# A four-layer attention kernel on eight cores: softmax and activation results worked on in PSUM, f32 products of layer 1 and of the keys and values turned into three f16 products, new orders on every engine

### Which function is being tuned?

```python
# L0
mp = ctx @ W_mem.T
attn = softmax(x @ mp.T / 16);  mc = attn @ mp
gate = sigmoid(concat[x, mc] @ W_gate.T + b_gate)
x = rmsnorm(x + gate * mc) * norm_w
# L1: vm selects per token one of two experts, "v" or "l"
y = rmsnorm(x) * ln_in_w
q, k, v = split(where(vm, y @ v_qkv, y @ l_qkv))        # 16 heads of 16, rotary on q and k
x = x + where(vm, causal(q, k, v) @ v_dense, causal(q, k, v) @ l_dense)
cq = (rmsnorm(x) * w2) @ cq_w;  ck, cv = split(ctx @ ckv_w)   # 16 heads of 8
x = x + softmax(cq ck / sqrt(8)) cv @ cdense_w
m = rmsnorm(x) * w3
x = x + where(vm, (silu(m @ v_gate) * (m @ v_up)) @ v_down, the same with l_)
# L2 and L3
q = (layernorm(x) * g + b) @ Wq;  k, v = split(ctx @ Wkv)     # 16 heads of 64
x = x + tanh(attn_gate) * (softmax(mask(q k / 8)) v) @ Wo
x = x + tanh(ff_gate) * gelu((layernorm(x) * g2 + b2) @ W1) @ W2
```

### What was edited?

- Layer 1's q, k and v, all keys and values of n = 2 and 3, and the cross scores of layer 1 become three f16 products of high and low parts. For this the q/k/v weights (6 chunks, split number 4) and the key/value weights (4 chunks for each n) are split as well, high parts by ACT, low parts by DVE or POOL, and the context too.
- Results stay in PSUM: exp is written back to its bank, the shift and the scaling of the softmax read and write PSUM, GELU and the scaled rows of the norms too; the low part is subtracted from PSUM. The score scale moves into the copy of q, the negated maximum comes out of the reduction itself (`negate=True`).
- Work moves from DVE to ACT: the normalised rows of layers 2 and 3 (`m_rows`), the high parts of y, of x3T and of the gated products (`m_y`, `l1_x3T`, `l1_h`). The expert masks are applied to rows before the transposes, which doubles these transposes in layer 1.
- Weight columns are reordered on the host so that heads lie in halves of the partitions; zero-padded keys and values (`km`, `vm`) and POOL's `m_keys` and `m_values` go away. POOL adds eps through a 257th column, and computes one more column of statistics (`nb`).
- Loads: the key/value weights of n = 3 are loaded with the first ones, into wB; the rest of w2 follows when the splits of the key/value weights are done, w3 as space of layer 1's weights comes free.
- Bank uses and the orders on PE, ACT, DVE and POOL are new throughout.

The core of the diff; `...` marks what is left out:

```diff
...
-            parts[1:1] = [(wB, "w2", WM_PARTS[0], s_wm[0][0])]
-            for to, src, (a, z), done in parts:
-                sp.dma_start(to[:, a:z], A[src][:, a:z]).then_inc(done, 16)
-
+            parts = [(wA[:, a:z], A["w1"][:, a:z], done) for (a, z), done in zip(W1_PARTS, s_w1)]
+            a, z = WM_PARTS[0]
+            parts[1:1] = [(WKV[2], A["w2"][:, a:z], s_wm[0][0])]
+            parts[3:3] = [(WKV[3], A["w3"][:, a:z], s_wm[1][0])]
+            for to, src, done in parts:
+                sp.dma_start(to, src).then_inc(done, 16)
+
+            sp.wait_ge(s_kv[2], KV_CHUNKS)
+            sp.wait_ge(s_kv[3], KV_CHUNKS)
+            for i in (1, 3, 4):
+                a, z = WM_PARTS[i]
...
-            sp.dma_start(WKV[:, a:z], A["w3"][:, a:z]).then_inc(s_wm[1][0], 16)
-            for (a, z), done in zip(WM_PARTS[1:], s_wm[0][1:]):
-                sp.dma_start(wB[:, a:z], A["w2"][:, a:z]).then_inc(done, 16)
-
-            for g in range(NT):
-                n, v, _, _ = counts["down", g]
-                sp.wait_ge(filled[n], v)
-            for (a, z), done in zip(WM_PARTS[1:], s_wm[1][1:]):
+            a, z = WM_PARTS[2]
+            sp.dma_start(wB[:, a:z], A["w2"][:, a:z]).then_inc(s_wm[0][2], 16)
+
+            for uses, (a, z), done in zip((("qk0", "qk1", "v"), ("gu0",), ("gu1",), ("gu2",)), WM_PARTS[1:], s_wm[1][1:]):
+                for use in uses:
+                    for g in range(NT):
+                        n, v, _, _ = counts[use, g]
+                        sp.wait_ge(filled[n], v)
...
+            def mm3(out_ap, terms, start=True, stop=True):
+
+                return mm(out_ap, [t for (ah, al), (bh, bl) in terms for t in ((ah, bl), (ah, bh), (al, bh))], start, stop)
...
             def l1_qk(g, part):
 
                 ps, done = fill(pe, f"qk{part}", g)
-                pe.wait_ge(s_w1[1], 16)
+                pe.wait_ge(s_split[4], QKV_CHUNKS)
                 read(pe, "xT", g)
-                w = lambda i, k: wA[:, W1_QKV + (i * KD + k) * 3 * D + (1 - part) * D:][:, 0:D]
-                mm(ps[:, 0:D], [(t[g][:, k, :], w(i, k)) for i, t in enumerate((yv, yl)) for k in range(KD)]).then_inc(done, 1)
+                at = lambda i, k: (i * KD + k) * 3 * D + (1 - part) * D
+                mm3(ps[:, 0:D], [([yq16[g][:, l, i, k, :] for l in range(2)], split_weight(4, at(i, k), D))
+                                 for i in range(2) for k in range(KD)]).then_inc(done, 1)
...
+            def l1_cs(g):
+                ps, done = [None] * NC, [None] * NC
+                for c in range(NC):
+                    ps[c], done[c] = fill(pe, f"c{c}", g)
+                pe.wait_ge(s1[g]["ckeys"], 1)
                 read(pe, "cq", g)
-                for b in range(NB):
-                    last = nc.tensor.matmul(ps[of_sequence(b), :], qT[g][:, 0, of_sequence(b)],
-                                            K1[g][:, c, b].rearrange("p h s -> p (h s)"), start=True, stop=True)
-                last.then_inc(done, 1)
+                for n, (l, m) in enumerate(((0, 1), (0, 0), (1, 0))):
+                    for b in range(NB):
+                        for c in range(NC):
+                            own = of_sequence(c)
+                            last = nc.tensor.matmul(ps[c][of_sequence(b), :], qc16[g][own, l, of_sequence(b)],
+                                                    Kc[g][own, m, b].rearrange("p h s -> p (h s)"), start=n == 0, stop=n == 2)
+                            if n == 2 and b == NB - 1:
+                                last.then_inc(done[c], 1)
...
+            def context(g):
+                pe.wait_ge(s_ctx[g][0], 1)
+                pe.wait_ge(s_ctx[g][1], 1)
+
             def m_k(n, g, c):
                 ps, done = fill(pe, f"k{c}.{n}", g)
-                pe.wait_ge(s_wm[n - 2][0], 16)
+                context(g)
+                pe.wait_ge(s_kv[n], KV_CHUNKS // 2)
                 for i in range(4):
                     f = WM_K + (4 * c + i) * P
-                    last = mm(ps[:, i * P:(i + 1) * P], [(WKV[:, f:f + P], cT[g])])
+                    last = mm3(ps[:, i * P:(i + 1) * P], [(kv_weight(n, f, P), [c16[g][:, l, :] for l in range(2)])])
                 last.then_inc(done, 1)
...
+            def kv_high(n, i):
+                act.wait_ge(s_wm[n - 2][0], 16)
+                copy(kv_parts(n, i)[0], WKV[n][:, i * CHUNK:(i + 1) * CHUNK]).then_inc(s_kv_high[n], 1)
...
                                                     accum_out=mx[c][g][:, 1, h:h + 1])
-                    last.then_inc(done, 1)
+                    last.then_inc(a["exp"], 1)
                 else:
-                    read(act, use, g)
-                    nc.scalar.activation(e[c][g][:], e[c][g][:], ACT.Exp, scale=scale).then_inc(a[g]["exp"], 1)
+                    act.wait_ge(a["row"], row_step(name, c, layer, "shift"))
+                    nc.scalar.activation(ps[:], ps[:], ACT.Exp).then_inc(a["exp"], 1)
...
-                        last = copy(KM[g][own, c * NJ:(c + 1) * NJ, :, a, :], ps[own, :].rearrange("p (r b s) -> p r b s", b=NB, s=S))
-                else:
-                    last = copy(K4[g][:, c * NJ * P:(c + 1) * NJ * P], ps[:])
-                last.then_inc(done, 1)
+                copy(KMt[n][g][:, c * NJ:(c + 1) * NJ].rearrange("p r b s -> p (r b s)"), ps[:]).then_inc(done, 1)
...
+            def m_rows(n, g, i):
+                act.wait_ge(sM[g]["nb"], 2 * (n - 2) + i + 1)
+                nc.scalar.activation(xn[g][:, 0:D], x[g], ACT.Identity, scale=stats[g][:, 9:10], bias=stats[g][:, 10:11]).then_inc(sM[g]["xn"], 1)
+
+            def m_y(use, n, g, at):
+                act.wait_ge(sM[g]["y"], at)
+                ps, _ = full(act, use, g)
+                copy(ym16[g][:, 0].rearrange("p k t -> p (k t)"), ps[:, 0:D]).then_inc(sM[g]["yhi"], 1)
...
+            def kv_low(n, i):
+                high, low = kv_parts(n, i)
+                dve.wait_ge(s_kv_high[n], i + 1)
+                nc.vector.tensor_tensor(low, WKV[n][:, i * CHUNK:(i + 1) * CHUNK], high, ALU.subtract).then_inc(s_kv[n], 1)
...
-            def shift(name, use, g, c, layer, scale):
-                a = att[name]
+                ps, done = full(dve, "kT", g)
+                dve.wait_ge(s_load["cst"], 16)
+                spread_keys(nc.vector, K1[g].rearrange("p c b h s -> p (c b) h s"), ps[:, 0:D].rearrange("p (n s) -> p n s", s=S),
+                            cst[:, C_HS:C_HS + HQ], [P, NC * NB, HQ, S]).then_inc(done, 1)
+
+            def shift(name, use, g, c, layer):
+                a = att[name][g][c]
+                ps, _ = full(dve, use, g)
+                nc.vector.tensor_reduce(mx[c][g][:, 0, :], heads(ps[:]), AX.X, ALU.max, negate=True).then_inc(a["row"], 1)
+                if c not in BY_HEAD[name]:
+                    dve.wait_ge(a["row"], row_step(name, c, layer, "max"))
+                    nc.vector.tensor_tensor(heads(ps[:]), heads(ps[:]), mx[c][g][:, 0, :].unsqueeze(2).broadcast_to([P, HH, S]),
+                                            ALU.add).then_inc(a["row"], 1)
+
+            def normalise(name, use, g, c, layer):
+                a = att[name][g][c]
+                dve.wait_ge(a["exp"], layer + 1)
                 ps, done = full(dve, use, g)
-                nc.vector.tensor_reduce(mx[c][g][:, 0, :], heads(ps[:]), AX.X, ALU.max).then_inc(a[g]["max"], 1)
-                dve.wait_ge(a[g]["max"], layer * NC + c + 1)
-                if c in BY_HEAD[name]:
-                    nc.vector.tensor_scalar(mx[c][g][:, 2, :], mx[c][g][:, 0, :], -scale, None, ALU.mult).then_inc(a[g]["shift"], 1)
-                else:
-                    nc.vector.tensor_tensor(heads(e[c][g][:]), heads(ps[:]), mx[c][g][:, 0, :].unsqueeze(2).broadcast_to([P, NH // NC, S]),
-                                            ALU.subtract).then_inc(done, 1)
-
-            def normalise(name, use, g, c, layer):
-                a = att[name]
-                if c in BY_HEAD[name]:
-                    read(dve, use, g)
-                else:
-                    dve.wait_ge(a[g]["exp"], count_of(name, c, layer, False))
-                    nc.vector.tensor_reduce(mx[c][g][:, 1, :], heads(e[c][g][:]), AX.X, ALU.add).then_inc(a[g]["sum"], 1)
-                    dve.wait_ge(a[g]["sum"], count_of(name, c, layer, False))
-                nc.vector.reciprocal(mx[c][g][:, 0, :], mx[c][g][:, 1, :]).then_inc(a[g]["rinv"], 1)
-                dve.wait_ge(a[g]["rinv"], layer * NC + c + 1)
-                nc.vector.tensor_tensor(heads(e[c][g][:]), heads(e[c][g][:]), mx[c][g][:, 0, :].unsqueeze(2).broadcast_to([P, NH // NC, S]),
-                                        ALU.mult).then_inc(a[g]["p"], 1)
+                if c not in BY_HEAD[name]:
+                    nc.vector.tensor_reduce(mx[c][g][:, 1, :], heads(ps[:]), AX.X, ALU.add).then_inc(a["row"], 1)
+                    dve.wait_ge(a["row"], row_step(name, c, layer, "sum"))
```

(187 more changed lines are left out.)

962 lines of the change are left out of this document (487 added, 475 removed), and 49 rows, old and new, of the table BANK_USES.

### Where does the old version spend its time?

How to read it: one execution, slowest core, us unless ns; L and a number is a source line. 1 busy time by engine, 2 the same in 40 slices (tenths; PEclk the granted TensorE clock), 3 DMA queues, 4 the chain that set the end, 5 groups by cost and what they waited for, 6 DMA issues and landing times.

```text
span 208.9 us, 4593 instructions; the slowest of 8 cores (204.8 to 208.9 us)
## 1 busy us (share of the span) xinstructions
PE 170.0 (81%) x1772; PEld 130.5 (62%) x1772; DVE 139.0 (67%) x281; ACT 114.5 (55%) x342; POOL 110.4 (53%) x104
## 2 busy tenths in 40 slices
PE   0999988969797962899599978887659699889694
PEld 0778866535284530897198766675548488677693
DVE  0053389798887838837775779858784878847641
ACT  2327794268489996667301129664354346783440
POOL 8900367947797469678910149978653663001100
PEclk9999999987999999589999999999988889999999
DMA  6999996000999200000000199400000000000001
GB/s 118 293 338 322 346 343 222 0 0 2 293 285 345 88 0 0 0 3 3 0 0 5 24 300 309 177 3 2 0 0 3 0 3 0 3 0 3 0 3 50
DMA packets 4052, 20.30 MB, mean 97 GB/s; under 512 B 576, under 2 KB 1472, under 8 KB 2112
## 3 DMA queue, kind: packets, MB, share of 16 engines
q1 hardware_dynamic: 4032, 20.02, 30.0%
HBM read 19.75 MB, written 0.26 MB: 96 GB/s over the span
## 4 chain that ended last, share of the span: by engine, by line
PE 43%; DVE 25%; ACT 16%; DMA 5%; issue 5%; POOL 4%; SPq 0%; POOLq 0%; ACTq 0%; DVEq 0%
PE bank_C L363 11%; PE bank_A L363 9%; PE bank_D L363 9%; PE bank_B L363 8%; ACT e L918 5%; DMA wB<-in_w 3%; DVE e L1334 3%; ACT wA L848 3%; DMA cst<-in_constants 2%; DVE pT L1398 2%; POOL stats L1584 2%; ACT km L848 2%; DVE y L1411 2%; DVE k L1371 1%; DVE mx L1316 1%
## 5 line engine op out<-in xcount | busy, mean ns | idle before, releaser
L1620 POOL TENSOR_TENSOR wA<-wA 128x512 f16<-128x512 f32 x34 | 41.6, 1237 | 14.5 <-DVE wA L1394 9.6
L1584 POOL TENSOR_TENSOR stats<-stats,neghalf 128x1 f32<-128x1 f32 x16 | 9.0, 565 | 43.1 <-DVE stats L1204 42.5
L1620 POOL TENSOR_TENSOR wB<-wB 128x512 f16<-128x512 f32 x16 | 19.3, 1234 | 3.2 <-ACT wB L848 3.2
L1394 DVE CAST wA<-wA 128x512 f16<-128x512 f32 x18 | 13.2, 762 | 2.8 <-POOL wA L1620 2.8
L848 ACT ACTIVATE wA<-wA 128x512 f16<-128x512 f32 x16 | 9.8, 630 | 9.4 <-POOL wA L1620 5.6
L1334 DVE TENSOR_TENSOR e<-e,mx 128x512 f32<-128x512 f32 x16 | 14.2, 887 | 0.5
L1589 POOL TENSOR_SCALAR stats<-stats 128x1 f32<-128x1 f32 x8 | 2.4, 302 | 19.7 <-ACT pT L864 19.7
L848 ACT ACTIVATE wB<-wB 128x512 f16<-128x512 f32 x16 | 9.8, 631 | 3.6 <-POOL wB L1620 3.6
L363 PE MATMUL bank_A<-k,wA 128*128 128x128 f16 x96 | 8.1, 266 | 4.2 <-DVE k L1371 4.2
L363 PEld LDWEIGHTS bank_A<-k,wA 128*128 128x128 f16 x96 | 7.8, 123 | 4.5 <-issue 4.5
L1398 DVE TENSOR_SCALAR pT<-x,stats 128x256 f32<-128x256 f32 x8 | 6.5, 810 | 5.3 <-POOL stats L1584 5.3
(11 more groups left out here) (314 smaller groups left out, 498.3 us busy)
## 6 DMA issues: line engine op xcount, KB each, us to landing
wA<-in_w SPq DMA_DIRECT2D x7, 1024.0 KB, 15.3
wB<-in_w SPq DMA_DIRECT2D x6, 1024.0 KB, 12.3
wA<-in_w SPq DMA_DIRECT2D x2, 1536.0 KB, 20.5
wA<-in_w SPq DMA_DIRECT2D x1, 768.0 KB, 15.7
w<-in_w_gate SPq DMA_DIRECT2D x1, 512.0 KB, 5.6
par<-in_params SPq DMA_DIRECT2D x1, 269.0 KB, 6.4
xT<-in_x_T SPq DMA_DIRECT2D x1, 256.0 KB, 4.3
x<-in_x_rows SPq DMA_DIRECT2D x1, 256.0 KB, 6.6
```

Of the source, the lines that this page charges most:

```text
L1394: nc.vector.tensor_copy(split_parts(n, i)[0], loaded_chunk(n, i)).then_inc(s_high[n], 1)
L1584: nc.gpsimd.tensor_tensor(stats[g][:, 9:10], stats[g][:, 8:9], neghalf[:], ALU.pow).then_inc(sems["r"], 1)
L1620: nc.gpsimd.tensor_tensor(lo, loaded_chunk(n, i), hi, ALU.subtract).then_inc(s_split[n], 1)
```

### How fast was the old version?

| | before |
|---|---|
| time, 3 runs | 212.04, 213.1, 214.2 us (median 213.1) |
| profiled execution, span of the slowest core | 208.9 us (cores 204.8 to 208.9); it has no time of its own beside the span |
| PE busy | 170.0 us (81%), 1772 matmuls |
| DVE busy | 139.0 us (67%), 281 instructions |
| ACT busy | 114.5 us (55%), 342 instructions |
| POOL busy | 110.4 us (53%), 104 instructions |
| DMA | 20.30 MB, 30% of 16 engines' span |
| mean granted clock of that core | 0.959 |
| chain that ended last | PE 43%, DVE 25%, ACT 16%, DMA 5%, issue 5%, POOL 4% |

### Faster or slower?

Change in run time: -6.7%.

The kernel after takes 197.75 us (median of four runs, 197.1 to 197.96), the kernel before 213.65 us over the same calls (212.04 to 214.79). The ratio is 0.9329, 95% interval 0.9251 to 0.9406: 14.3 us less (0.0671 of 213.6). The medians themselves differ by 15.9 us, since the ratio leaves out executions in which one half of the chip ran at a lower clock, and the medians do not.

What follows compares the result with a forecast made beforehand. The prediction took the kernel as bound by an engine-changing dependence chain (43% PE, 25% DVE), no engine saturated over the whole span. Its terms summed to -13.5 us, 199.6, taken as 200 us, with 190 to 210 in eight of ten cases.

Steps and rivals of the forecast that it cites:

- The weight load: Chain's 6.76 us wait for the rest of w2 shrinks to about 1, no longer waiting for all keys and values: -5.5 us.
- The masking on POOL: POOL's masking of the parked values, 2.12 us on the chain plus work queued behind it, goes away: -3 us.
- The f16 products: Four key blocks on PE fall from 1.14 to 0.67 us; a third of about 10 us saved counts: -3 us.
- The norms and softmaxes: DVE loses about 30 us (rows, scalings, negations, casts) against 10 for new low parts: -7 us for ten norms.
- The splitting at the front: From 20 to 34 us, q/k/v and key/value chunks are split on ACT and DVE before the first q/k/v product: +4 us.
- The other side: ACT's and DVE's splitting holds back layer 1 by 10 us or more, ACT stretches softmaxes: 218 us; slower by over 1%: 0.07.
- The +1 us for doubled transposes and more work on ACT: Doubled transposes and more ACT work in the middle of the kernel add 1 us.

### Why was the prediction right in its total, and which of its terms were not?

The change made the kernel 14.3 us faster by the ratio (0.9329, 0.9251 to 0.9406) and 15.9 us by the medians, 213.65 and 197.75 us; 200 us had been forecast from a sum of terms worth 13.5 us. **The main cause is that the handling of keys and values left the path: with an earlier weight load, one copy for each use, and no spreading and masking on POOL, the kernel before alone takes 205.5 us (ratio 0.9624, 0.9544 to 0.9704), 8.0 us less.** Next stand the splitting of layer 1's feed-forward inputs from PSUM on two engines (4.5 us by ratios, 5.6 by medians: put back on DVE in SBUF, the kernel after takes 203.4), the f16 products (3.9 or 6.1 us: back in f32, 203.8) and the softmaxes kept in PSUM (2.1 or 3.5 us: back in SBUF, 201.25). One part runs the other way: rows of the norms and high casts of layers 2 and 3 on ACT cost 3.6 us by ratios, 2.5 by medians. That the total came out near the forecast is in part luck, as the terms below show.

- **The weight load, forecast at 5.5 us, was worth 1.9.** The chain of the kernel before showed 6.76 us of waiting for a DMA, and this was booked almost whole. With that load moved early and nothing else changed, the kernel took 212.05 us (ratio 0.9912). The pieces that then filled the same time on the chain were POOL's 1.27, 2.85 and 1.31 us (low parts and spread keys), a softmax on DVE and ACT, and copies of 0.38 us on ACT. A wait on the chain is worth no more than its lead over the other work. In the kernel before PE itself was idle for only 1.08 us ahead of the product that this load released; through the rest of the 6.76 us it had other products to do. The load was also misread: what arrived late was the key/value part of the third layer's weights, not the rest of the second layer's.
- **The masking on POOL, forecast at 3 us, was worth more.** On top of the early load, one copy in place of two or more for each use gave 1.8 us (209.97), not clear of the noise and without a term of its own, and leaving out the spreading and masking gave 4.4 (205.53). Loads, copies and masks together: 8.5 forecast, 8.0 measured. The total held by luck: the load gave too little and the rest too much.
- **The f16 products, forecast at 3 us, were worth 3.9.** By the medians it is 6.1. Four key blocks went from 1.14 to 0.67 us as worked out. Of 10 us of PE's saving a third was booked as reaching the end. With the products back in f32 PE is busy for 173.9 us against 167.9, so the saving is 6.0 us, and two thirds of it or more reach the end; PE is busy for 18.46 of 18.70 us between 34 and 52.7 us.
- **The norms and softmaxes, forecast at 7 us for DVE's relief, gave 3.0 net by ratios (2.1 + 4.5 - 3.6) and 6.6 by medians.** So the size of this term may hold; one of its steps does not. It assumed that all work moved from DVE to ACT pays. In layer 1 scaling, cast and subtraction of 1.14, 1.35 and 1.53 us on DVE became 0.85 on ACT and 0.89 on DVE, and this pays. In layers 2 and 3 the move does not pay. DVE's 810 ns for the rows of a norm was read as that operation's price, but it was the mean of 0.41 us in four cases and 1.12 to 1.24 us in four that ran beside a large operation of POOL: one a mask, three the low parts of weights. Removing the masks alone leaves a mean of 722 ns. Where no large operation of POOL stands beside them, all eight take 413 ns; ACT takes 595. With rows and casts back on DVE the kernel takes 195.2 us (ratio 0.916, 0.9092 to 0.9228), better than the kernel after by 3.6 us by ratios, 2.5 by medians. The gain is in layer 2: 38.4 to 38.5 us on every core against 41.0 to 42.6.
- **The splitting at the front, forecast to cost 4 us, cost 1.4** when layer 1's first dense layer is done (47.2 us after the first product against 45.8), and 3.7 were already gained at tile 1's (58.5 against 62.2). Layer 0 itself ends 6.1 us later. All this is counted from the first product, which itself comes 2.3 us earlier at the median core, as it no longer waits for the constants. The forecast had no term for that, and no run isolates it. A part of the 6.1 us goes with TensorE's clock. In the kernel after PE waits twice between its first products, and on seven of eight cores products run at the lower rate until 15 to 20 us: on five from the first one on, on cores 2 and 5 again from 12 us, after they had reached the higher rate at 9. In the kernel before five cores leave the lower rate by 11 us and three at 15. Core 4 of the kernel after left it by 7 us. The same four products on core 6 and on core 4:

```profile
13.93 2.08 PE L377 MATMUL bank_B<-w,xT 128*128 128x256 f32 x4
```

```profile
11.09 1.13 PE L377 MATMUL bank_B<-w,xT 128*128 128x256 f32 x4
```

  2.08 against 1.13 us is the ratio of the levels of 1.2 and 2.4 GHz, nearly. The granted clock of the profile reads 1.00 on core 6 in this stretch, so there the lower rate is read from the durations alone; on core 5, where the same four products took 2.08 us too, it reads 0.50 (us, busy us of PE, PEld, DVE, ACT and POOL, granted clock, DMA share, GB/s):

```profile
12.00:16.00 4.00, 4.00 (x12) 2.90 (x12) 1.61 (x9) 0.00 (x0) 0.00 (x0) 0.50 1.00 321
```

  Core 4 ends at 186.7 us, the others at 191.6 to 196.1. It reaches the end of layer 0 23.3 us after its first product, the median core 26.9 and the kernel before 20.8. So by this one core some 3.6 of the 6.1 us go with the clock, and some 2.5 are left for the new order. The Trainium skill, "TensorE: Matmul & The Clock Gate", section "Part 1: The HAM clock gate", says that the throttled clock is the default of an idle array and that activity releases it. The first products of every core agree (1.19 to 1.20 us for the first four of 128x128, on core 4 as well, against 0.71 for such four later). Why core 4 got to the higher rate earlier with the same products and the same gaps stays open. Keeping PE busy is no gain by itself here, though: with 134 products added in its waits the granted clocks rose to 0.965 to 0.991 and the time to 204.5 us.
- **The other side, 218 us by ACT's and DVE's splitting, did not come.** ACT rose from 10.55 to 11.89 of 14.00 us and DVE from 9.41 to 10.80 between 20 and 34 us; neither filled it.
- **The +1 us for doubled transposes and more work on ACT** was not measured by itself.

That one operation of DVE has several prices was the hidden variable of this case. The scaling of a softmax, both f32 operands in SBUF: means of 887 and 982 ns, of single ones 0.69 us with POOL idle and up to 1.71 us (before) and 2.33 us (results of the kernel after put back into SBUF) beside POOL's large operations. With the scores in PSUM: 691 ns in every case, POOL busy or not. Rows of a norm, in the kernel before: 410 to 1241 ns for the same shape. The Trainium skill, "SBUF — State Buffer", section "Who interferes with whom", says that a DVE operation with two SBUF inputs or in a two-port mode contends with GpSimd for one shared pair of ports (in the first case with an operation of GpSimd that reads SBUF), and that the loser blocks for the whole instruction. These numbers agree: the operations of two to three times the length are those that start while a large operation of POOL runs, and reading from PSUM takes the operation out of its way. No run was made for the lock alone.

### What carries over to other kernels?

Before the length of a wait on the chain is booked as a gain, read what every other engine does in that stretch: here a wait of 6.76 us was worth 1.9, as PE had other products to do for all but 1.08 us of it, and POOL, DVE and ACT took the wait's place on the chain. Before moving an operation for its mean price, look at its single times and at what the other engines do beside the long ones: an operation of 810 ns on average was moved to an engine where it took 595, when it took 413 where it stood as soon as no large operation of POOL ran beside it. Take a bundled redesign apart, since a part that costs 2.5 to 3.6 us can hide in a gain of 14.3, and compare all parts with the same executions before adding them up.

### What did the runs show of the hardware that was not expected?

- DVE's time for a fixed shape with operands in SBUF depends on POOL's activity by a factor of two to three: rows of a norm of 128x256 took 0.41 us each where POOL did nothing large and 1.12 to 1.24 us beside its masks or low parts; the subtraction of a 128x512 low part from SBUF took 1523 ns beside low parts, with the masks (before) or without them (1524), and 692 ns with POOL idle. The scaling of a softmax took 0.69 us from SBUF with POOL idle and 0.69 us from PSUM always.
- The lower rate at the start lasted until 15 to 20 us on seven cores of one execution, and core 4 had left it by 7 us. The granted clock of the profile need not show it: 1.00 on core 6, 0.50 on core 5, with the same durations. The low clock also comes back later. Window of the kernel after (us, PE, PEld, DVE, ACT, POOL busy, PEclk, DMA share, GB/s):

```profile
70.40:88.30 17.90, 15.41 (x210) 12.96 (x209) 12.73 (x26) 10.95 (x38) 12.84 (x13) 0.81 0.01 2
```

  In the kernel before the same stage reads

```profile
76.20:97.70 21.50, 15.59 (x199) 13.57 (x199) 13.36 (x25) 14.87 (x43) 16.96 (x16) 0.84 0.01 2
```

  so PE's work there is the same, at about the same clock, and the stage is 3.6 us shorter: its waits went, ACT's busy time fell by 3.9 us and POOL's by 4.1.
- A granted clock nearer to full speed went with a longer time: 0.965 to 0.991 at 204.5 us against 0.921 to 0.973 at 197.75 us.
